# One exponential over two key ranges in a quantised attention with four key ranges

## The chip, the cores and the metric

The program runs on one core of one Trainium2 chip. The metric is the time that the device takes for one execution, in microseconds (us), lower is better.

## What is computed

A block of two gated cross-attention layers with a mixture-of-experts layer behind each, on 800 tokens of width 256, against a context of 8 x 1444 = 11552 rows. The change touches the second cross-attention only. Cut to that, the reference is:

```python
# x: 800 tokens x 256; cond: 11552 rows x 256; H = 16 heads of hd = 16
q = (x @ Wq + bq) * scale;  k, v = split(cond @ Wkv + bkv)
q = _fq_sym(q, axis=-1); k = _fq_sym(k, axis=-1)      # fake int8, scale by row
v = _fq_sym(v, axis=2)
attn = softmax(einsum('bhqd,bhkd->bhqk', q, k))       # over all 11552 keys
attn = _fq_unsigned(attn, axis=-1)                    # fake uint8: round(a / (max/255))
out = einsum('bhqk,bhkd->bhqd', attn, v) @ Wp + bp
```

Every query row sees all 11552 keys. Since the largest probability of a row becomes 255, the kernel computes `exp(s - max + ln 255)`, rounds it to uint8, and divides by the sum of the unrounded values at the end.

## The kernel before

`build_program` runs the stages one after the other: norms, first attention, experts, `kv1` and `q1` (keys, values and queries of the second attention, written to DRAM), `attention1` (line 1451), and the last expert layer. Of the span of 3557.6 us, `attention1` holds some 1370.

**Tiles.** A tile is 128 queries of one head. 16 heads x 6 full tiles give 96 (`NMAIN`); the 32 queries left of each head are put together by fours into 4 more, so `NTILE` is 100. The 11552 keys of a tile are cut into `NR` = 4 ranges g of `RK` = 2888, and each range into two units (1536 and 1352 keys), one for each half of six PSUM banks. So a tile has `NU` = 8 units u0 to u7, where units 2g and 2g+1 make up range g.

**What happens to a unit and a range.** TensorE makes the scores of a unit (L1721, for the left-over tiles L1732, whose keys `kl` are loaded range by range on the SP queue, L1522). VectorE evacuates the unit with its scale into `sc` and takes the row's maximum on the way (L1665). With all eight maxima of tile t there, VectorE forms the largest (L1631) and the bias `ln 255 - max` (L1638). Since VectorE works in the order in which it is given, these stand inside the next tile: the largest of tile t-1 behind u0 of tile t, the bias of tile t-1 behind u1 of tile t. ScalarE then takes the exponential of each range of tile t-1 (L1608), from `sc` to the uint8 buffer `pi`, and sums it into `sums`. SP turns each range by a DMA transpose from `pi` to `pp` (L1536, `turn`), GpSimd (POOL) converts it from uint8 to bf16 into `pt` (L1594), and TensorE multiplies it with the values (L1759), 18 units (`VLAG`) behind the scores. At the end of each head VectorE sums `sums`, inverts it and scales the output (L1642, L1646, L1654).

**Buffers and semaphores.** `sc` is a ring of `NPAIR` = 6 slots, each for one range, so one and a half tiles. Range g of tile t has slot (4t + g) mod 6 and overwrites what was range 4t + g - 6 in the count of all ranges. So ranges 0 and 1 of tile t overwrite ranges 2 and 3 of tile t-2, and ranges 2 and 3 of tile t overwrite ranges 0 and 1 of tile t-1. The count of finished exponentials is the semaphore `exp_done`, which starts at `EXP0` = 6. VectorE waits for it at the first unit of a range:

```python
                    if s == 0:                                   # L1662
                        dve.wait_ge(exp_done, NR * t + g + 1)    # L1663
```

`pi`, `pp` and `pt` have one place for each range. ScalarE therefore waits for `pt_in[g]` (the last tile's transpose of that range has landed), SP for `exp_done` and for POOL's conversion of the last tile, and POOL for the landing and for the values of the last tile (`pv_done`). Each engine and the SP queue work strictly in order. `wait_apart` is a wait that a counter instruction (`passed`) follows, to keep two waits apart.

Of the kernel before, what the change touches and what calls it, by code (L numbers as in the profile page):

```python
# [21 lines left out]
ACT = mybir.ActivationFunctionType  # L22
AX = mybir.AxisListType

P = 128
# [51 lines left out]
def wait_apart(eng, sem, value, passed):  # L77


    eng.wait_ge(sem, value)  # L80
    eng.sem_inc(passed, 1)
# [989 lines left out]
NR = 4  # L1071
RK = B * SE // NR
# [5 lines left out]
QT1 = T // P  # L1078
# [372 lines left out]
def attention1(nc, ident, q_dram, nsq_dram, nsql_dram, k_dram, v_dram, sv_dram, Wp, bp, out):  # L1451
    C = H1 * HD1
    NPAIR = 6
# [6 lines left out]
    with ExitStack() as ctx:  # L1460
        sp = Space(nc, ctx, "a1")
# [10 lines left out]
        sc = sp.sb("sc", [P, NPAIR, RK])  # L1472
        pi = sp.sb("pi", [P, NR, NB * 2 * P], U8)
# [1 line left out]
        pt = sp.sb("pt", [P, NR, NB, 2, P], BF16)  # L1475
        mx = sp.sb("mx", [P, 2, NU])
        nb = sp.sb("nb", [P, 2])
        sums = sp.sb("sums", [P, 3, QT1, NR])
        osc = sp.sb("osc", [P, 2, QT1])
        ao = sp.sb("ao", [P, NT, C])  # L1480
        wp = sp.sb("wp", [P, DC, D])
# [14 lines left out]
        pt_in = [sp.sem(f"pt_in{g}") for g in range(NR)]  # L1496
# [100 lines left out]
        @block.scalar  # L1597
        def _(act):
            act.wait_ge(set_up, 1)
            act.nop().then_inc(exp_done, EXP0)  # L1600

            def exps(tile, t, slot, k, first=False):
                act.wait_ge(bias_done, tile + 1)
                act.wait_ge(o_evac, EVAC0 + slot[1])
                for g in range(NR):
                    if not first:
                        wait_apart(act, pt_in[g], 16 * tile, passed)
                    act.activation(pi[:, g, 0:RK], sc[:, (NR * t + g) % NPAIR, :], ACT.Exp,  # L1608
                                   bias=nb[:, t % 2:t % 2 + 1], scale=1.0,
                                   accum_out=sums[:, slot[0], k, g:g + 1]).then_inc(exp_done, 1)  # L1610

            for t in range(2 * QT1):
                exps(t, t, (t // QT1, 0), t % QT1, first=(t == 0))
            for hp in range(1, H1 // 2):
                for t in range(2 * QT1):
                    exps(hp * (2 * QT1) + t, t, (t // QT1, 2 * hp + t // QT1 - 1), t % QT1)
            for lt in range(NLEFT):
                exps(NMAIN + lt, NMAIN + lt, (2, 0), lt)
# [195 lines left out]
def build_program(nc, a, out):  # L1814

    def dram(name, shape, dt=F32):
        return nc.dram_tensor(name, shape, dt, kind="Internal").ap()

    xa, xb, xc = (dram(f"x_{n}", (T, D)) for n in "abc")
    add0, add1, add2, add3 = (dram(f"add_{n}", (T, D)) for n in range(4))  # L1820
    q_dram = dram("q_int", (H1, 2 * HD1, T), F16)
    nsq_dram, nsql_dram = dram("q_scale", (P, NMAIN)), dram("q_scale_last", (TR, H1))
    k_dram = dram("k_split", (H1, P, RK), F16)
    v_dram = dram("v_int", (H1, P, NR * CH, HD1), BF16)
    sv_dram = dram("v_scale", (H1 * HD1, 1))
    with ExitStack() as ctx:
        sp = Space(nc, ctx, "all")
        ident, ones, xnT = sp.sb("ident", [P, P]), sp.sb("ones", [P, P]), sp.sb("xnT", [P, DC, T])
        constants(nc, ident, ones)
        layer_norm(nc, "ln0", ident, a["x"], None, None, None, xnT)  # L1830
        attention0(nc, ident, ones, xnT, a["ctxT"], a["maskT"], a["Wq0"], a["bq0"], a["Wk0"], a["bk0T"], a["Wv0"],
                   a["bv0T"], a["Wo0"], a["qn_w"], a["kn_w"], add0.rearrange("(b s) d -> b s d", b=B))
        with nc.sbuf_tensor("all_xrow", [P, NT, D], F32) as xrow:
            layer_norm(nc, "ln1", ident, a["x"], add0, a["g_xattn"][0:1, 0:1], xa, xnT, xrow)
            moe0(nc, ident, ones, xnT, xrow, a["gateT0"], a["wi0"], a["wo0"], add1)
        layer_norm(nc, "ln2", ident, xa, add1, a["g_ffn"][0:1, 0:1], xb, xnT)
        kv1(nc, ident, ones, a["ctxT"], a["Wkv1"], a["bkv1"], k_dram, v_dram, sv_dram)
        q1(nc, ident, xnT, a["Wq1"], a["bq1"], q_dram, nsq_dram, nsql_dram)
        attention1(nc, ident, q_dram, nsq_dram, nsql_dram, k_dram, v_dram, sv_dram, a["Wp1"], a["bp1"], add2)
        layer_norm(nc, "ln3", ident, xb, add2, a["g_xattn"][0:1, 1:2], xc, xnT)  # L1840
        moe1(nc, xnT, a["gateT1"], a["Wgu1"], a["Wd1"], add3)
        layer_norm(nc, "end", ident, xc, add3, a["g_ffn"][0:1, 1:2], out, None)
# [39 lines left out]
```

## Time and profile before

| | us |
|---|---|
| median of 3 runs | 3565.56 |
| lowest, highest run | 3559.91, 3572.76 |
| the profiled execution's own time | 3559.31 |
| its span in the profile | 3557.6 |
| L1665, VectorE, 800 evacuations | 1281.7 busy |
| L1608, ScalarE, 400 exponentials | 1076.1 busy |
| L1594, POOL, 400 conversions | 1092.6 busy |

How to read the views. The page cuts the span into 40 slices of 89 us; each digit is an engine's busy share in tenths, PEclk the clock that TensorE was granted, in tenths of 2.4 GHz. A timeline row gives start and duration in us, engine, source line, operation, output<-input and their shapes, and in brackets the idle time ahead of it and who ended that. A row of windows gives: start:end, length, then busy time (and number of instructions) of PE (TensorE), PEld (its weight loads), DVE (VectorE), ACT (ScalarE) and POOL, then the granted clock as a share, the busy share of the DMA engines, and GB/s. A row of groups gives: line, engine, operation, names, shapes, count, then busy us, mean ns of one, and idle us before with who ended it. A row of waits gives who waited <- for whom: us in total, times, longest. Instructions overlap a little at their ends, so starts are compared with starts.

### The profile page before, as it was taken

The page shows a single profiled execution, that of the slowest core. Times are in us where ns is not written, and L with a number is a line of the kernel's source. Part 1 is how long each engine was busy: PE and PEld are TensorE (multiplying, and loading weights), DVE is VectorE, ACT ScalarE, POOL GpSimd, SP SyncE. Part 2 cuts the span into 40 slices and gives each one's busy share as a digit, 9 for nine tenths or more (in the row PEclk, how much of TensorE's full clock was granted, in tenths as well). Part 3 has the DMA queues.
Part 4 walks back from the last instruction along what each step waited for, and adds up shares of the span by engine and source line. Part 5 has one row for each costly group of instructions (what it writes and reads, how often), then busy time and mean ns, then how long its engine had stood idle before and what let it go on. Part 6 is the DMA issues. An engine that isn't in the chain of part 4 may idle for free. (4 is left out here: it accounts for less than half of the span.)

```text
span 3557.6 us, 51152 instructions
## 1 busy us (share of the span) xinstructions
PE 2718.7 (76%) x20104; PEld 1740.0 (49%) x20104; DVE 2559.3 (72%) x3371; ACT 1687.9 (47%) x1661; POOL 1584.7 (45%) x700
## 2 busy tenths in 40 slices
PE   6899999999999948577623766666666666675597
PEld 3566666566666636466521344444444444442354
DVE  6466666666666632288892999999999999994332
ACT  2342423343424300033210788888888888884010
POOL 0122222323232310045412688888888888884000
PEclk9899999999999969799855899999999999995698
DMA  3000000000000023223224777877777877779201
GB/s 120 1 17 2 17 18 2 17 2 18 17 2 1 2 97 118 80 70 82 64 75 91 135 139 138 155 138 139 140 139 138 150 143 138 141 134 204 68 31 50
DMA packets 715358, 287.56 MB, mean 81 GB/s; under 512 B 639454, under 2 KB 696318, under 8 KB 714734
## 3 DMA queue, kind: packets, MB, share of 16 engines
q1 hardware_dynamic: 715118, 284.29, 37.8%
q8 instruction: 159, 2.61, 0.3%
q14 instruction: 81, 0.66, 0.1%
HBM read 101.38 MB, written 25.55 MB: 36 GB/s over the span
## 5 line engine op out<-in xcount | busy, mean ns | idle before, releaser
L1665 DVE CUSTOM_DVE_ANT_0 a_sc<-a_banks,a_sq 128x1536 f32<-128x1536 f32 (+1 forms) x800 | 1281.7, 1645 | 47.1 <-PE a_banks L1732 33.8
L1594 POOL TENSOR_SCALAR a_pt<-a_pp 128x3072 bf16<-128x3072 uint8 x400 | 1092.6, 2751 | 275.6 <-DMA a_pp<-a_pi 254.7
L1608 ACT ACTIVATE a_pi<-a_sc,a_nb 128x2888 uint8<-128x2888 f32 x400 | 1076.1, 2691 | 269.5 <-DVE a_nb L1638 266.5
L1721 PE MATMUL a_banks<-a_kb,a_qb 128*128 128x512 f16 (+1 forms) x2304 | 613.5, 376 | 370.1 <-DVE a_mx L1665 369.5
L309 POOL TENSOR_TENSOR a_big<-a_big 128x2400 f32<-128x2400 f32 x32 | 168.4, 5263 | 913.0 <-ACT a_big L669 913.0
L1759 PEld LDWEIGHTS a_banks<-a_vb,a_pt 128*128 128x128 bf16 x9408 | 372.7, 96 | 210.6 <-DMA a_bpb<-in_bp 34.1
L1721 PEld LDWEIGHTS a_banks<-a_kb,a_qb 128*128 128x128 f16 x2304 | 164.3, 98 | 548.3 <-DVE a_mx L1665 442.6
L1759 PE MATMUL a_banks<-a_vb,a_pt 128*128 128x16 bf16 x9408 | 386.6, 170 | 36.4 <-DMA a_bpb<-in_bp 34.0
L394 PE MATMUL a_banks<-a_QT,a_KT 128*128 128x400 f32 (+1 forms) x768 | 278.0, 514 | 0.9
L531 DVE SCALAR_TENSOR_TENSOR a_big<-a_banks,a_krs,a_mt 128x400 f32<-128x400 f32 (+1 forms) x384 | 241.2, 633 | 43.0 <-PE a_banks L394 31.4
L408 PE MATMUL a_banks<-a_big,a_V 128*128 128x400 f32 (+1 forms) x768 | 270.1, 504 | 0.0
L645 ACT ACTIVATE a_ksq<-a_banks,a_bk 128x512 f32<-128x512 f32 (+1 forms) x96 | 63.5, 662 | 378.9 <-PE a_banks L359 374.4
L566 DVE TENSOR_TENSOR a_big<-a_big,a_banks 128x1600 f32<-128x1600 f32 x96 | 169.0, 1816 | 80.4 <-PE a_banks L427 80.4
L371 PE MATMUL a_banks<-a_wv,a_cx 128*128 128x128 f32 (+1 forms) x1536 | 213.9, 300 | 0.0
L371 PEld LDWEIGHTS a_banks<-a_wv,a_cx 128*128 128x128 f32 (+1 forms) x1536 | 195.8, 202 | 22.8 <-issue 19.9
L408 PEld LDWEIGHTS a_banks<-a_big,a_V 128*128 128x128 f32 (+1 forms) x768 | 143.7, 190 | 121.7 <-issue 19.6
L394 PEld LDWEIGHTS a_banks<-a_QT,a_KT 128*128 128x128 f32 (+1 forms) x768 | 139.6, 189 | 125.3 <-DVE a_big L531 18.5
L675 ACT COPY a_total<-a_banks 128x400 f32<-128x400 f32 x32 | 15.7, 492 | 341.8 <-PE a_banks L415 341.8
L359 PE MATMUL a_banks<-a_cx,a_wk 128*128 128x512 f32 (+1 forms) x384 | 170.2, 581 | 0.5 <-ACT a_QT L627 0.5
L669 ACT ACTIVATE a_big<-a_big 128x1600 f32<-128x1600 f32 x96 | 147.9, 1541 | 12.0 <-DVE a_big L566 11.7
L1206 POOL TENSOR_TENSOR kv_vrow<-kv_vraw,kv_bias 128x512 f32<-128x512 f32 (+1 forms) x48 | 61.6, 1283 | 167.5 <-ACT kv_vraw L1276 167.5
L1240 PE MATMUL kv_kp<-kv_w,kv_ctx 128*128 128x256 f32 (+1 forms) x384 | 116.2, 431 | 23.5 <-DVE kv_kb L1305 9.3
(228 smaller groups left out, 3321.6 us busy)
## 6 DMA issues: line engine op xcount, KB each, us to landing
a_cx<-in_ctxT SPq DMA_DIRECT2D x8, 1444.0 KB, 6.0
a_kb<-k_split SPq DMA_DIRECT2D x16, 722.0 KB, 4.6
a_kl<-k_split SPq DMA_DIRECT2D x16, 722.0 KB, 9.7
kv_ctx<-in_ctxT SPq DMA_DIRECT2D x20, 512.0 KB, 4.2
k_split<-kv_kT SPq DMA_DIRECT2D x80, 128.0 KB, 2.4
m_wi<-in_wi SPq DMA_DIRECT2D x8, 1024.0 KB, 8.5
m_wo<-in_wo SPq DMA_DIRECT2D x8, 1024.0 KB, 10.8
a_pp<-a_pi SPq DMA_TRANSPOSE x400, 3.7
```

Of the source, the lines that this page charges most:

```text
L309: pool.tensor_tensor(tmp[:, :, :], pT[:, 0:6, :], pT[:, 6:12, :], ALU.add).then_inc(sum_own, 1)
L359: mm = pe.matmul(bank[3 + i][:, 0:w], wk[:, k, g * HD:(g + 1) * HD], cx[:, b % 2, k, at:at + w], start=(k == 0), stop=(k == DC - 1))
L371: mm = pe.matmul(bank[j][0:n, i * HD:(i + 1) * HD], cx[:, b % 2, k, c * P:c * P + n], wv[:, k, g * HD:(g + 1) * HD], start=(k == 0), stop= ...
L394: pe.matmul(bank[c % 3][0:n, 0:W], KT[:, c * P:c * P + n], QT[:, G * g:G * (g + 1), b * S:(b + 1) * S], start=True, stop=True).then_inc(s_ ...
L408: mm = pe.matmul(OB[:, 0:W], V[0:n, s % 2, c, :], pT[0:n, c, :], start=(c == 0), stop=(c == KC - 1))
L531: dve.scalar_tensor_tensor(out=sc[0:n, c, :].rearrange("p (h q) -> p h q", h=G), in0=bank[c % 3][0:n, 0:W].rearrange("p (h q) -> p h q", h=G),
L566: dve.tensor_tensor(pT[:, at, :], sc[:, at, :], MB[:, 0:W].unsqueeze(1).to_broadcast([P, THIRD, W]), ALU.add).then_inc(sub_done, 1)
L1594: pool.tensor_scalar(pt[:, g], pp[:, g].bitcast(U8).rearrange("p b (q s) -> p b s q", s=2), 1.0, 0.0, ALU.mult, ALU.add).then_inc(conv_don ...
L1608: act.activation(pi[:, g, 0:RK], sc[:, (NR * t + g) % NPAIR, :], ACT.Exp, bias=nb[:, t % 2:t % 2 + 1], scale=1.0, accum_out=sums[:, slot[0 ...
L1665: dve.tensor_tensor_reduce(sc[:, (NR * t + g) % NPAIR, UAT[s]:UAT[s] + w], flat[:, s * 3 * BANK:s * 3 * BANK + w], sq[:, t:t + 1].to_broad ...
L1721: mm = pe.matmul(psum[:, b, 0:w], qb[:, par, g, qt * P:(qt + 1) * P], kb[:, par, at:at + w], start=True, stop=True)
L1759: mm = pe.matmul(to, pt[0:rows, g, blk, c, :], values(g * CH + 2 * blk + c)[0:rows], start=(u == 0 and k == 0), stop=(u == NU - 1 and k == ...
```

## The change

ScalarE now takes the exponential of two ranges at once: ranges 0 and 1, then 2 and 3, each 2 x 2888 = 5776 elements, from two neighbouring slots of `sc` to two rows of `pi`. Slots stay neighbours, as 4t + g is even for even g and the ring has six. Ahead of each it waits for the landing of both ranges' transposes. Its end raises `exp_done` by two. The sum goes over both ranges into one entry, so `sums` has two entries for a tile in place of four. All other engines' programs, and the values for which they wait, stay as they are.

```diff
-        sums = sp.sb("sums", [P, 3, QT1, NR])
+        sums = sp.sb("sums", [P, 3, QT1, NR // 2])
...
             def exps(tile, t, slot, k, first=False):
                 act.wait_ge(bias_done, tile + 1)
                 act.wait_ge(o_evac, EVAC0 + slot[1])
-                for g in range(NR):
+                for g in range(0, NR, 2):
                     if not first:
                         wait_apart(act, pt_in[g], 16 * tile, passed)
-                    act.activation(pi[:, g, 0:RK], sc[:, (NR * t + g) % NPAIR, :], ACT.Exp,
+                        wait_apart(act, pt_in[g + 1], 16 * tile, passed)
+                    at = (NR * t + g) % NPAIR
+                    act.activation(pi[:, g:g + 2, 0:RK], sc[:, at:at + 2, :], ACT.Exp,
                                    bias=nb[:, t % 2:t % 2 + 1], scale=1.0,
-                                   accum_out=sums[:, slot[0], k, g:g + 1]).then_inc(exp_done, 1)
+                                   accum_out=sums[:, slot[0], k, g // 2:g // 2 + 1]).then_inc(exp_done, 2)
```

## Rows read from the trace of the kernel before

**Rows 1.** Page, part 2: 40 slices of 89 us, VectorE, ScalarE, granted clock.

```profile
DVE  6466666666666632288892999999999999994332
ACT  2342423343424300033210788888888888884010
...
PEclk9899999999999969799855899999999999995698
```

**Rows 2.** One window, the attention's main stretch: us, busy time and instructions by engine.

```profile
1985.00:3184.50 1199.50, 833.14 (x11238) 515.37 (x11238) 1199.50 (x1726) 1014.85 (x749) 1019.49 (x374) 1.00 0.77 141
```

**Rows 3.** Timeline, VectorE, one tile: start us, duration us, engine, line, operation, shapes.

```profile
2403.43 0.14 DVE L1638 TENSOR_SCALAR a_nb<-a_top 128x1 f32<-128x1 f32 x1
...
2406.65 1.74 DVE L1665 CUSTOM_DVE_ANT_0 a_sc<-a_banks,a_sq 128x1536 f32<-128x1536 f32 x1
...
2412.98 1.74 DVE L1665 CUSTOM_DVE_ANT_0 a_sc<-a_banks,a_sq 128x1536 f32<-128x1536 f32 x1
...
2416.21 0.14 DVE L1638 TENSOR_SCALAR a_nb<-a_top 128x1 f32<-128x1 f32 x1
```

**Rows 4.** Timeline, ScalarE, the same tile; idle time before in brackets.

```profile
2403.71 2.70 ACT L1608 ACTIVATE a_pi<-a_sc,a_nb 128x2888 uint8<-128x2888 f32 x1 [1.93 <-DVE a_nb L1638]
...
2406.41 2.69 ACT L1608 ACTIVATE a_pi<-a_sc,a_nb 128x2888 uint8<-128x2888 f32 x1
...
2416.49 2.70 ACT L1608 ACTIVATE a_pi<-a_sc,a_nb 128x2888 uint8<-128x2888 f32 x1 [1.93 <-DVE a_nb L1638]
```

**Rows 5.** Timeline, all engines, the last exponential and VectorE behind it.

```profile
3282.57 2.69 ACT L1608 ACTIVATE a_pi<-a_sc,a_nb 128x2888 uint8<-128x2888 f32 x1
...
3285.39 0.17 DVE L1642 TENSOR_REDUCE a_osc<-a_sums 128x4 f32<-128x16 f32 x1 [11.03 <-ACT a_pi L1608]
```

**Rows 6.** Timeline, all engines, a tile that also finishes a head.

```profile
2442.06 2.70 ACT L1608 ACTIVATE a_pi<-a_sc,a_nb 128x2888 uint8<-128x2888 f32 x1 [1.93 <-DVE a_nb L1638]
...
2445.19 1.70 DVE L1665 CUSTOM_DVE_ANT_0 a_sc<-a_banks,a_sq 128x1536 f32<-128x1536 f32 x1
```

**Rows 7.** Groups by form, ScalarE, whole span: busy us, mean ns, idle before.

```profile
L669 ACT ACTIVATE a_big<-a_big 128x1600 f32<-128x1600 f32 x96 | 147.9, 1541 | 12.0 <-DVE a_big L566 11.7
...
L621 ACT ACTIVATE a_qst<-a_qst 128x16 f32<-128x16 f32 x6 | 1.3, 216 | 21.9 <-DVE a_qst L501 21.9
```

**Rows 8.** One line's instructions (L1536) and groups of the main stretch (L1594).

```profile
DMA to landing us min/median/max: 3.6/3.7/11.9
...
L1594 POOL TENSOR_SCALAR a_pt<-a_pp 128x3072 bf16<-128x3072 uint8 x374 | 1021.2, 2752 | 181.0 <-DMA a_pp<-a_pi 165.1 <-PE a_banks L1759 13.2 <-issue 1.8
```

**Rows 9.** Timeline, all engines, the first tiles.

```profile
1965.84 0.15 DVE L1638 TENSOR_SCALAR a_nb<-a_top 128x1 f32<-128x1 f32 x1
...
1966.03 2.70 ACT L1608 ACTIVATE a_pi<-a_sc,a_nb 128x2888 uint8<-128x2888 f32 x1 [35.72 <-DVE a_nb L1638]
...
1969.47 1.76 DVE L1665 CUSTOM_DVE_ANT_0 a_sc<-a_banks,a_sq 128x1536 f32<-128x1536 f32 x1 [0.18 <-PE a_banks L1721]
```

**Rows 10.** Window of the left-over tiles, and the list of waits.

```profile
3184.50:3283.50 99.00, 64.32 (x806) 30.00 (x806) 52.45 (x77) 52.85 (x41) 52.73 (x20) 0.50 0.99 197
...
DVE a_sc L1665 <- PE a_banks L1732: 33.8, 14, 11.7
```

**Rows 11.** Timeline, TensorE, values and the next scores.

```profile
2407.36 0.54 PE L1759 MATMUL a_banks<-a_vb,a_pt 128*128 128x16 bf16 x12
2408.46 0.82 PE L1721 MATMUL a_banks<-a_kb,a_qb 128*128 128x512 f16 x3 [0.56 <-DVE a_mx L1665]
```

**Rows 12.** Windows in the first attention, clock is third from the end.

```profile
191.01:194.42 3.41, 3.23 (x29) 3.04 (x28) 3.38 (x3) 3.41 (x5) 0.00 (x0) 1.00 0.02 5
194.42:197.83 3.41, 3.41 (x17) 2.75 (x16) 0.30 (x3) 2.96 (x4) 2.07 (x1) 0.50 0.00 0
```

**Rows 13.** Timeline, VectorE, half clock with values between the scores.

```profile
1979.58 0.15 DVE L1638 TENSOR_SCALAR a_nb<-a_top 128x1 f32<-128x1 f32 x1
...
1983.21 1.76 DVE L1665 CUSTOM_DVE_ANT_0 a_sc<-a_banks,a_sq 128x1536 f32<-128x1536 f32 x1 [0.18 <-PE a_banks L1721]
```
## The prediction

> **What bounds the kernel now.** I read the page's shares and slices first, then the stretch of the second attention as one window, then one tile of it in time order on each engine. The change touches only `attention1`, so only slices 21 to 37 of the page matter: there VectorE shows 9 tenths or more in nearly every slice, with TensorE's granted clock at full [rows 1]. Taken as one window, the main stretch of 1199.5 us has VectorE busy for all 1199.5, ScalarE for 1014.9 and POOL for 1019.5 [rows 2]. So VectorE sets the pace, and ScalarE, which the change edits, is not full. In time order one tile costs VectorE 12.78 us, bias to bias (2416.21 - 2403.43) [rows 3]. ScalarE's four exponentials begin 0.28 us after the bias instruction starts, follow each other every 2.70 us (2406.41 - 2403.71), and ScalarE then stands idle for 1.93 us [rows 4].
>
> What decides here is a ring, and how much slack it has. I call the eight evacuations of a tile u0 to u7; u4 is the first of key range 2. The six-slot buffer `sc` makes u4 of tile t overwrite the slot of range 0 of tile t-1, so L1663 waits for that exponential. And that exponential can't start earlier, since its bias is only issued behind u1 of tile t. In the rows the exponential starts at 2403.71 and u4 at 2406.65, 2.94 us later [rows 3, 4]. How soon could u4 have started? At the end of the stage VectorE does wait for ScalarE: exponential at 3282.57, VectorE's next instruction at 3285.39, 2.82 us after [rows 5]. So u4 has 0.12 us of slack. I followed this distance through all tiles: of the 93 tiles from 3 to 95, 78 have 0.11 to 0.13 us, and the 15 that also finish a head (an extra sum and a reciprocal between u2 and u4) have 0.31, one of them being 3.13 us from start to start [rows 6].
>
> **The change, part by part.** (1) Two exponentials of 2888 elements become one of 5776. The trace has no such size. Two ACTIVATE forms from SBUF to SBUF give the slope: 1600 elements in 1541 ns, 16 in 216 ns, (1541 - 216)/1584 = 0.836 ns an element [rows 7]. The pair then takes 2.70 + 2888 x 0.836 = 2.70 + 2.41 = 5.11 us. The bounds: 2.70 more if nothing of the fixed part is saved; I take 2.41, because both rows are the same kind of instruction on the same memory. A lower bound is hard to justify below 2.4, as the slope holds over two quite different functions.
>
> (2) `exp_done` rises by two at the end of the pair. u4 needs range 0 only, but now gets it with range 1: its earliest start goes from 2.82 to 5.23 us behind the start of the exponential. Behind u4 on VectorE's own queue stand u5 to u7, u0, the maximum, u1 and the next bias, so all of it shifts, and ScalarE's next start with it. The new ring: 5.23 us to u4, then from u4 to the next exponential as before, 2416.49 - 2406.65 = 9.84 us; together 15.07 against 12.78, that is 2.41 - 0.12 = 2.29 us more a tile. That it repeats in every tile, and isn't caught up, is because the ring holds nothing with room: VectorE has no idle time in it.
>
> (3) The other waits of the ring buffer. u0 of the next tile needs range 2, at 2403.71 + 3 x 2.69 + 0.13 = 2411.91 before, against a start at 2412.98 [rows 3]. Now pair 1 ends at 2403.71 + 2 x 5.11 + 0.13 = 2414.06, but u0 itself moves to 2415.27: 1.2 us of room, no cost. u2 and u6 find theirs released already. The bias wait of L1637 looks two tiles back: nothing.
>
> (4) The waits that ScalarE gains (range 1's transpose ahead of pair 0, range 3's ahead of pair 1) look one tile back; what is queued behind them is the exponential alone. Range 1 of a tile is turned within the next 7 us or so of its pair's end, and is asked for 10 us after that end: nothing. The transposes on SP's queue now come in twos. Landing takes 3.7 us in the median [rows 8]; I estimate the second of two at 6 us after the pair ends. POOL's conversion of range 0 (2.75 us [rows 8]) then ends at 5.2 + 3.8 + 2.8 = 11.8 us after the exponential's start. TensorE asks for it behind u0 of the tile after next: -3.5 + 15.07 + 1.7 + 0.8 = 14.0. Room 2.2 us, against 2.35 before. I cost it at nothing; if a head's load (every sixth tile) eats this cover, it is up to 3 us for each of 16 heads.
>
> (5) `sums` holds half the entries: the reduction of 128x24 becomes 128x12, under 0.02 us for each of 17. Nothing.
>
> (6) The ends. Tiles 1 and 2 run at the lower clock with more room: 3.44 us in tile 1 [rows 9], slack 0.62, and 0.52 in tile 2, so 1.79 + 1.89 = 3.7 us. The four left-over tiles are paced by the loads of `kl`, not by VectorE: 52.5 us busy of 99, DMA share 0.99, and 33.8 us of waits on L1732 [rows 10]. Tile 96 has slack 0.68 and loses 1.7; the later u4s have 4.9 us and more, which covers 2.41. But a `kl` load is queued on SP behind the transpose of range 0, now 2.4 us later, at two of the tiles: +5 us, between 0 and 12. Tail: pair 1 ends 0.6 us earlier, its first transpose starts later: +1, between -1 and +3.
>
> (7) TensorE's clock. The stall leaves TensorE idle. Now its values end at 2407.90 and its next scores start at 2408.46, 0.56 us [rows 11]; with the stall in between it is 2.85 us in every tile. In the first attention, 2.75 us of one-column products (L381, inside the first window of the rows) is followed by a stretch at half clock, 1.2 GHz [rows 12]. So short falls are likely. Their price is small: at the lower level with values in between, VectorE waits 0.18 us for a pair of evacuations [rows 13]. I take 40 tiles x 0.2 = 8 us; bounds 0 and, at half clock throughout, tile 1's pace of 1979.58 - 1965.84 = 13.74 us [rows 9, 13]: (13.74 - 12.78) x 96 less what falls under the stall, about 77 us.
>
> The sum: 78 x 2.29 + 15 x 2.10 = 178.6 + 31.5 = 210.1; + 3.7 + 1.7 + 5 + 1 + 8 = 229.5 us. Against the profiled execution's own 3559.3 us that is 3788.8; the median of the runs shown is 6.3 us above it, so 3795 us, +6.4%.
>
> One rule speaks directly against the change, and the row that bears on it is ScalarE's 1.93 us of idle time in each tile. The Trainium skill (Perfetto Trace Analysis, Optimizing Scalar/DVE Operations) says that grouping into larger operations helps throughput if the engine is saturated, and that where Scalar or Vector isn't saturated but causes bubbles on another engine, breaking instructions up may let work finish sooner. By its first half the sum would be a gain, by its second a loss; the rows put this kernel under the second.
>
> **The rivals.** (A) *ScalarE is the bound after all*, and the saved fixed part is won: two pairs save 2 x 0.29 us a tile, 100 tiles, -58 us, 3507 us. The place is L1608, and it decides if the chain of four exponentials, not the ring through u4, closes the period. For it: u4's slack is only 0.12 us. Against it: 1.93 us idle before each tile's first exponential [rows 4]. Chance 1%. In the Trainium skill (same section) this is what grouping brings when the engine is saturated.
> (B) *No stall*: the pair is so quick that u4 still finds its slot free. It decides at a pair of 2.70 + 0.12 = 2.82 us, 0.04 ns for an added element; the slope says 0.836. Or the semaphore lets u4 past earlier than I count. Time 3566 us, no change. 2%.
> (C) *No fixed part is saved* (the pair 5.40): 93 x 0.29 = 27 us more, 3822 us. For it: two-row patterns are nowhere in these rows. 7%.
> (D) *The clock stays at 1.2 GHz* through most of the stage, the 2.85 us gap each time undoing it: 3795 + 69 = 3864 us. For it: rows 12. Against: before and after the gap TensorE is as dense as now, and now it has the full clock. 8%.
> (E) *Values come late*: paired transposes and head loads hold conversion up, and TensorE's queue holds the scores behind it: 16 x 3 = 48, 3843 us. POOL waited 165 us for transposes already [rows 8], though most of it was room. 5%.
>
> **How the numbers follow.** The forecast, the ring through u4 at 2.3 us a tile, has 77%: 3795 us. Its unknown costs (kl 0 to 12, tail, clock 0 to some 25, the slope) span 3770 to 3825, and C and most of E lie within 3850. The range 3768 to 3850 leaves out A, B, D and the far part of E, some 13%. About 0.3% is what a measurement of this kernel can tell from no change. Faster 1%, within 2%, slower 97%.
>
> **What would show it.** In the profile after: L1608 with 200 instructions of about 5.1 us; L1665 with some 220 us of idle time released by ScalarE at L1608, some 2.3 us at each u4 and none at u0, u2, u6; a bias-to-bias distance of 15.07 us; ScalarE's idle time near 15.07 - 10.2 = 4.9 us a tile; TensorE's busy time unchanged. If the waits stand at u0, step 3 is wrong; if they are released by TensorE, step 7 or E; if the pair takes 5.4 us, C. The prediction fails outright if VectorE isn't seen waiting for ScalarE at all.

## The result and the profile after

The change makes the kernel slower: 3826.06 us median (3819.95 to 3832.24, 4 runs) against 3568.82 (3559.91 to 3572.76, 4 runs), a ratio of 1.0725 with a 95% interval of 1.0696 to 1.0753. The forecast was 3795 us, range 3768 to 3850. In the profiled executions it is 3819.95 against 3559.31 us, 260.6 us more.

The page of the changed kernel, engine slices and the three groups of the ring:

```profile
span 3818.2 us, 50752 instructions
...
DVE  6566666666666323888748888888888888885332
ACT  2333333333333010332036666666666666664110
...
PEclk9899999999999697997558888888888888885699
...
L1667 DVE CUSTOM_DVE_ANT_0 a_sc<-a_banks,a_sq 128x1536 f32<-128x1536 f32 (+1 forms) x800 | 1300.7, 1658 | 289.4 <-ACT a_pi L1610 222.1
L1594 POOL TENSOR_SCALAR a_pt<-a_pp 128x3072 bf16<-128x3072 uint8 x400 | 1092.1, 2754 | 539.3 <-DMA a_pp<-a_pi 527.7
L1610 ACT ACTIVATE a_pi<-a_sc,a_nb 128x5776 uint8<-128x5776 f32 x200 | 1020.2, 5101 | 550.4 <-DVE a_nb L1640 539.6
```

Two lines are longer than before, so L1608 is now L1610, L1638 is L1640, L1665 is L1667. VectorE, at 9 tenths before [rows 1], has 8; ScalarE's exponentials are 56 us cheaper in total and its waits for the bias twice as long; TensorE's granted clock, full before, is 8 tenths. The new line is 222.1 us in which VectorE waits for ScalarE.

One tile in time order, all engines, one stretch of the changed kernel (answers to [rows 3, 4, 11]):

```profile
2414.63 1.76 DVE L1667 CUSTOM_DVE_ANT_0 a_sc<-a_banks,a_sq 128x1536 f32<-128x1536 f32 x1 [0.25 <-PE a_banks L1723]
...
2417.87 0.15 DVE L1640 TENSOR_SCALAR a_nb<-a_top 128x1 f32<-128x1 f32 x1
...
2418.25 5.11 ACT L1610 ACTIVATE a_pi<-a_sc,a_nb 128x5776 uint8<-128x5776 f32 x1 [5.22 <-DVE a_nb L1640]
...
2421.23 0.74 PE L1723 MATMUL a_banks<-a_kb,a_qb 128*128 128x512 f16 x3 [0.38 <-DVE a_mx L1667]
...
2421.81 0.54 PE L1761 MATMUL a_banks<-a_vb,a_pt 128*128 128x16 bf16 x12
...
2423.36 5.09 ACT L1610 ACTIVATE a_pi<-a_sc,a_nb 128x5776 uint8<-128x5776 f32 x1
2423.49 1.76 DVE L1667 CUSTOM_DVE_ANT_0 a_sc<-a_banks,a_sq 128x1536 f32<-128x1536 f32 x1 [2.31 <-ACT a_pi L1610]
```

The first row is u0, which waits 0.25 us for TensorE. The last row is u4: 2.31 us idle, released by ScalarE, 5.24 us behind the start of the exponential. The pair takes 5.11 us.

Who waited for whom at L1667, and two windows (columns as in the section on the profile before): the main stretch, and 6.8 us behind one stall.

```profile
  ACT a_pi L1610: 222.1, 97
  PE a_banks L1734: 35.5, 13
  PE a_banks L1723: 30.5, 121
```

```profile
1985.00:3430.00 1445.00, 970.39 (x11125) 553.50 (x11125) 1210.32 (x1715) 954.70 (x372) 1011.65 (x371) 0.83 0.62 116
...
2410.70:2417.50 6.80, 6.27 (x57) 3.15 (x54) 6.55 (x10) 2.33 (x2) 5.39 (x2) 0.51 0.89 169
```

Against 1.00 in [rows 2], the granted clock is 0.83 on average, and not at one level: behind the stall it is at 1.2 GHz, 0.51 in this window. L1723 now makes VectorE wait 121 times over the whole stage, against 9 before. In tiles 3 to 95 it is 63 waits at u0 and 52 at u6 of over 0.1 us, and none before. Each of the 115 ends while the clock is at 1.2 GHz, or at most 0.3 us after.

I measured periods from bias to bias. From tile 2's bias to tile 95's, 93 tiles, they sum to 1193.6 us before and 1448.7 after: 255.1 of the 260.6 us. The shortest period is 15.19 us, the mean 15.58, where I had forecast 15.07 plus a little for the clock. So the stall explains most, and two smaller things are in the rest, which the experiments take apart: bias to exponential is 0.38 us here and 0.28 before, and something adds 0.39 us on average to the shortest period.

### The profile page after: what moved, and what is told of

The parts are those of the page before. It is cut to its first block and busy times, and to the rows that moved or that the text cites. A ratio compares the mean times of both kernels' runs of the same rounds, so it can differ in the third digit from the quotient of the medians.

```text
span 3818.2 us, 50752 instructions
## 1 busy us (share of the span) xinstructions
PE 2862.1 (75%) x20104; PEld 1781.5 (47%) x20104; DVE 2579.8 (68%) x3371; ACT 1631.9 (43%) x1261; POOL 1584.5 (41%) x700
## 5 line engine op out<-in xcount | busy, mean ns | idle before, releaser
L1667 DVE CUSTOM_DVE_ANT_0 a_sc<-a_banks,a_sq 128x1536 f32<-128x1536 f32 (+1 forms) x800 | 1300.7, 1658 | 289.4 <-ACT a_pi L1610 222.1
L1594 POOL TENSOR_SCALAR a_pt<-a_pp 128x3072 bf16<-128x3072 uint8 x400 | 1092.1, 2754 | 539.3 <-DMA a_pp<-a_pi 527.7
L1610 ACT ACTIVATE a_pi<-a_sc,a_nb 128x5776 uint8<-128x5776 f32 x200 | 1020.2, 5101 | 550.4 <-DVE a_nb L1640 539.6
L1723 PE MATMUL a_banks<-a_kb,a_qb 128*128 128x512 f16 (+1 forms) x2304 | 773.3, 456 | 488.4 <-DVE a_mx L1667 479.3
L1761 PEld LDWEIGHTS a_banks<-a_vb,a_pt 128*128 128x128 bf16 x9408 | 404.8, 101 | 280.2 <-issue 126.6
L1723 PEld LDWEIGHTS a_banks<-a_kb,a_qb 128*128 128x128 f16 x2304 | 184.0, 107 | 697.8 <-DVE a_mx L1667 552.5
L1761 PE MATMUL a_banks<-a_vb,a_pt 128*128 128x16 bf16 x9408 | 403.3, 173 | 34.6 <-DMA a_bpb<-in_bp 34.6
```

Of the source, the lines that this page charges most:

```text
L1594: pool.tensor_scalar(pt[:, g], pp[:, g].bitcast(U8).rearrange("p b (q s) -> p b s q", s=2), 1.0, 0.0, ALU.mult, ALU.add).then_inc(conv_don ...
L1610: act.activation(pi[:, g:g + 2, 0:RK], sc[:, at:at + 2, :], ACT.Exp, bias=nb[:, t % 2:t % 2 + 1], scale=1.0, accum_out=sums[:, slot[0], k, ...
L1667: dve.tensor_tensor_reduce(sc[:, (NR * t + g) % NPAIR, UAT[s]:UAT[s] + w], flat[:, s * 3 * BANK:s * 3 * BANK + w], sq[:, t:t + 1].to_broad ...
L1723: mm = pe.matmul(psum[:, b, 0:w], qb[:, par, g, qt * P:(qt + 1) * P], kb[:, par, at:at + w], start=True, stop=True)
L1761: mm = pe.matmul(to, pt[0:rows, g, blk, c, :], values(g * CH + 2 * blk + c)[0:rows], start=(u == 0 and k == 0), stop=(u == NU - 1 and k == ...
```

## Experiments

Each is a change to the changed kernel, if not said otherwise. All compute the full result. The time of before that each is held against was 3563 to 3568 us.

**1. The landing waits ahead of the bias wait.**

```diff
+                if not first:
+                    wait_apart(act, pt_in[0], 16 * tile, passed)
+                    wait_apart(act, pt_in[1], 16 * tile, passed)
                 act.wait_ge(bias_done, tile + 1)
...
-                    if not first:
+                    if g and not first:
```

> The changed kernel, with ScalarE's two landing waits for ranges 0 and 1 placed ahead of its wait for the bias, so that they are over while it is idle. Theory T1 (a part of the tile period that I didn't forecast is the serial cost of the wait-and-count pairs that stand between the bias and the first exponential): from the start of the bias to the start of the exponential it took 0.19 us with none of them, 0.29 with one, 0.39 with two; so the distance falls to 0.19 us, the shortest tile period from 15.19 to 14.99 us, and the time by 0.20 x 97 = 19 us, from 3826 to about 3807. Rival T1' (the 0.39 us comes from ScalarE having been idle for longer): the distance stays 0.39 and the time stays 3826 within its spread.

Measured: 3804.17 us (3802.43 to 3806.67), ratio to before 1.0675 (1.0659 to 1.0691): 22 us less than the changed kernel. The pair of rows, VectorE and then ScalarE of this run:

```profile
2494.88 0.15 DVE L1643 TENSOR_SCALAR a_nb<-a_top 128x1 f32<-128x1 f32 x1
...
2500.35 1.76 DVE L1670 CUSTOM_DVE_ANT_0 a_sc<-a_banks,a_sq 128x1536 f32<-128x1536 f32 x1 [2.16 <-ACT a_pi L1613]
```

```profile
2495.11 5.11 ACT L1613 ACTIVATE a_pi<-a_sc,a_nb 128x5776 uint8<-128x5776 f32 x1 [5.01 <-DVE a_nb L1643]
```

The distance is now 0.23 us, not the 0.19 of the very first tile, but 0.15 less than the 0.38 of the changed kernel, though ScalarE has been idle as long (5.01 against 5.22 us). So the waits are a serial cost, and T1' falls. They were met long before; what costs is passing through them. The shortest period is 15.04 us (14.99 expected), 0.15 less, which is 14 us over the 93 tiles. The other part of the 22 us goes with the clock, which was at 1.2 GHz for less of the time here (0.86 on average against 0.83; 50 waits at u0 against 63); that the new place of the waits caused this is not shown.

**2. TensorE's gap partly filled.** The extra scores write the same values to the same banks, before the unit is reported.

```diff
+                    if t < NMAIN and u in (4, 5):
+                        pe.wait_ge(a_done, DONE0 + NU * t + u - 1)
+                        for _ in range(u - 3):
+                            unit(u)
                     scores(unit, t, u)
```

> The changed kernel, with the scores of unit 4 made twice and those of unit 5 three times in the 96 full tiles, before they are reported as ready; both have time to spare in the stall. Theory T2 (the rest of the excess, 0.39 us a tile over the shortest period, is TensorE at 1.2 GHz behind its idle gap: waits at u0 and u6): TensorE's gap falls from 2.85 to some 1.25 us, the granted clock of the main stretch rises from 0.83 to near 1.00, VectorE's waits for TensorE at u0 and u6 vanish, the mean tile period falls from 15.58 to about 15.2 us and the time by some 33 us, to 3793. Rival T2' (the waits come from the values being late behind paired transposes, or from the order on TensorE): the waits stay or grow by the added work, and the time is 3826 or more.

Measured: 3811.19 us (3808.5 to 3813.78), 15 us less, not 33. The gap was still 1.70 us and the clock 0.92. The waits for TensorE at u6 fell from 56 tiles to 5, those at u0 from 69 to 51 (of all 100 tiles; the kernel before has 6 of each, all outside tiles 3 to 95); mean period 15.34. More work and less time speak for the clock, but the waits at u0 left the question open, so I came back to it (run 7).

**3 and 4. Each half of the change alone.**

```diff
-                for g in range(0, NR, 2):
+                for k3, (g, n) in enumerate(((0, 2), (2, 1), (3, 1))):   # run 3
+                for k3, (g, n) in enumerate(((0, 1), (1, 1), (2, 2))):   # run 4
```

> Half of the change: ranges 0 and 1 in one exponential, 2 and 3 each in its own. Theory T (the ring through u4, which waits for range 0 of the tile before): all of the loss is here; period as in the changed kernel, u4 5.24 us behind the exponential, time 3826 within 10 us. Rival R (each long exponential costs a like amount, by its length or its later transposes): half of the 257 us, about 3697.

> The other half: ranges 0 and 1 each in their own exponential, 2 and 3 in one. Theory T: u4 is free again, and the next slot that comes late is range 2's, for which u0 of the next tile waits: 2.69 x 2 + 5.10 + 0.13 = 10.61 us behind the first exponential; with 3.23 us from u0 to the bias and 0.29 to the next exponential the period is 14.13 us, the stall 1.35 us and stands at u0, not at u4; 95 x 1.35 = 128 us more than before, 3697, and up to 30 more if the clock falls as well, so 3697 to 3727. Rival R1 (only a late range 0 costs, u0 has room enough as I forecast for the whole change): 3569, the time of before. The rival R of the first half expects 3697 too; it is told apart by the other half and by where the stall stands.

Measured: ranges 0 and 1 paired 3819.57 us (3815.99 to 3831.32), ranges 2 and 3 paired 3684.64 (3679.84 to 3690.86), ratio 1.034 (1.0323 to 1.0356). With the first half the stall is that of the whole change. Its list of waits:

```profile
DVE a_sc L1667 <- ACT a_pi L1610: 221.8, 97, 3.4
```

With the second half VectorE's rows are:

```profile
2503.23 0.15 DVE L1640 TENSOR_SCALAR a_nb<-a_top 128x1 f32<-128x1 f32 x1
...
2511.29 1.56 DVE L1667 CUSTOM_DVE_ANT_0 a_sc<-a_banks,a_sq 128x1352 f32<-128x1352 f32 x1
...
2514.12 1.76 DVE L1667 CUSTOM_DVE_ANT_0 a_sc<-a_banks,a_sq 128x1536 f32<-128x1536 f32 x1 [1.26 <-ACT a_pi L1610]
...
2517.36 0.15 DVE L1640 TENSOR_SCALAR a_nb<-a_top 128x1 f32<-128x1 f32 x1
```

The stall has moved to u0 (the evacuation ahead of the maximum). The period, 2517.36 - 2503.23, is 14.13 us, as worked out. The time is 12 us under 3697; some 5 of them are the extra of the 15 tiles that finish a head, which now hides inside the stall, and the rest was not traced. The clock fell here too, to 0.84 in the window of [rows 2], and VectorE waited for TensorE at u4 in 45 of the 93 tiles; yet the mean period is 14.14 us, and the 30 us that I had allowed for the clock did not come. These waits stand ahead of the stall at u0 and only shorten it, whereas in the whole change those at u6 and u0 stand behind the stall at u4, on the way to the next bias. The two halves cost 253 and 118 us and the whole 257: not a sum, but the later of two arrivals. Rival R falls, and R1 too: the room that I found at u0 for the whole change is there only because u4 has stalled already.

**5 and 6. Slack put into the ring.** The maximum and the bias go right behind the tile's own last evacuation; run 6 does the same to the kernel before.

```diff
-                    if u == 0 and t:
-                        largest(t - 1)
-                    if u == 1 and t:
-                        bias(t - 1)
...
                     if head is not None and u == 4:
                         outputs(*head)
+                largest(t)
+                bias(t)
```

> The changed kernel, with the maximum and the bias of a tile right behind its own last evacuation, no longer behind u0 and u1 of the next tile: the exponentials start 3.2 us earlier against VectorE's row of evacuations. Theory T (the pair costs only what it makes u4 wait in the ring; nothing else in it costs): u4 comes 0.07 + 1.68 + 1.48 + 1.68 + 1.48 = 6.39 us after the bias, its slot is free after 0.39 + 5.24 = 5.63 us, so the stall at u4 is gone. VectorE pays for waiting on its own last result, some 0.12 us ahead of the maximum and 0.20 us ahead of the bias as at the last tile of before, less the 0.07 hidden before: 0.25 us a tile, period 13.03, time 3566 + 24 = 3590 within 10. TensorE keeps the full clock. Rival R (the longer instruction, later sums or transposes in twos cost by themselves): the time stays well above that, 3650 or more.

> The kernel before, with the same early maximum and bias: what the move costs without pairs. Theory T: VectorE paces both, so the same 3590 us, and the two agree within 8 us: with slack in the ring the pair is worth nothing and costs nothing. Rival R: pairs lose against singles here too, by tens of us.

Measured: pairs 3618.6 us (3610.49 to 3623.78), ratio 1.0144 (1.012 to 1.0169); singles 3615.72 (3614.73 to 3626.3), ratio 1.0145 (1.0123 to 1.0168). The pair's own cost is gone: in the 93 tiles VectorE never waits for ScalarE, and the two agree within 3 us. So with room in the ring there is nothing in the long exponential, the joint sum or the twin transposes that costs by itself. But both are 26 to 29 us above my number. The shortest period is 13.09 us (13.03 expected), the mean 13.43 and 13.45. TensorE's row with pairs, where u2's scores wait for u0:

```profile
2525.56 0.82 PE L1718 MATMUL a_banks<-a_kb,a_qb 128*128 128x512 f16 x3 [1.00 <-DVE a_mx L1667]
```

A gap of 1.00 us, and the same window as in [rows 2] has the clock at 0.84:

```profile
1985.00:3184.50 1199.50, 908.16 (x10687) 525.78 (x10686) 1176.11 (x1651) 917.88 (x357) 975.11 (x359) 0.84 0.73 135
```

**7 and 8. The gap filled further, and both extras together.**

```diff
+                    if 0 < t < NMAIN and u in (4, 5):
+                        pe.wait_ge(a_done, DONE0 + NU * t + u - 1)
+                        for _ in range(u - 3):
+                            unit(u)
+                    if t < NMAIN and u == 5 and NU * t + u >= VLAG:
+                        value_piece(NU * t + u - VLAG)
+                        unit(u)
+                        scores(unit, t, u)
+                        continue
```

> A second filling of TensorE's gap, as the first left a gap of 1.70 us and the clock at 1.2 GHz for 231 of 1405 us (488 in the changed kernel): scores of unit 4 twice; those of unit 5 twice, then the values, then twice more before they are reported. The gap in the stall falls to some 0.9 us. Theory T2 (0.39 us a tile above the shortest period is the clock): next to no time at 1.2 GHz in the main stretch, waits for TensorE at u0 and u6 gone, mean period some 15.24 us, time 3826 - 31 = 3795 us. Rival T2' (the waits at u0, which the first filling left at 51 of 69, have another cause): they stay, the period stays near 15.34 and the time near the first filling's 3811.

> The same filling together with the landing waits ahead of the bias wait. If both extras are separate parts of the period, they add up: 3795 - 20 = 3775 us, and what is left over the time before is the bare slot stall. If one hides the other, the time stays near 3795.

Measured: 3793.47 us (3787.34 to 3798.95), ratio 1.0642 (1.0616 to 1.0668); and with the waits first 3773.96 (3771.87 to 3776.14), ratio 1.0582 (1.0563 to 1.0601). TensorE and the window of run 7:

```profile
2504.03 1.31 PE L1723 MATMUL a_banks<-a_kb,a_qb 128*128 128x512 f16 x6
2506.36 0.82 PE L1723 MATMUL a_banks<-a_kb,a_qb 128*128 128x512 f16 x3 [1.02 <-DVE a_mx L1667]
```

```profile
1985.00:3184.50 1199.50, 885.19 (x10422) 516.43 (x10420) 1019.42 (x1460) 811.29 (x317) 859.77 (x315) 1.00 0.63 119
```

The clock is back at 1.00, the stall at u4 is nearly unchanged (VectorE's waits for ScalarE are 219.5 us in all, against 222.1), and the waits for TensorE at u0 and u6 stand at 6 and 5 tiles, against 6 and 6 in the kernel before. Mean period 15.21 us. T2' falls. The two extras are separate and add up.

**9. The early bias with the gap filled.** On run 5, the scores of unit 1 twice.

```diff
+                    if 0 < t < NMAIN and u == 1:
+                        pe.wait_ge(a_done, DONE0 + NU * t + u - 1)
+                        unit(u)
                     scores(unit, t, u)
```

> The pairs with the early bias (3618.6 us, 25 to 30 more than I expected), with the scores of unit 1 made twice in the 95 full tiles behind the first, which fills the 1.00 us gap that TensorE has there. Theory T2 (what was left over was the clock again: 518 of 1405 us at 1.2 GHz although the gap was only 1.00 us): the clock stays at 2.4 GHz, the waits for TensorE at u4 (54) and u6 (42) vanish, the mean period falls from 13.43 to some 13.15 us and the time by 93 x 0.28 = 26 us to about 3592. Rival (pairs or the early bias cost by themselves, for instance through later transposes): 3618 or more.

Measured: 3590.67 us (3587.51 to 3597.23), ratio 1.0073 (1.0048 to 1.0098), mean period 13.15:

```profile
1985.00:3184.50 1199.50, 863.79 (x11215) 530.23 (x11216) 1192.39 (x1688) 938.91 (x365) 994.06 (x365) 1.00 0.76 138
```

So the 28 us were the clock, and no wait for TensorE is left in the 93 tiles. (The 518 us at 1.2 GHz in the expectation take in the left-over tiles, where this run and the kernel before are at 1.2 GHz as well; in the window of [rows 2], run 5 has 382.) What is left over before, some 27 us, is what VectorE pays for waiting on its own maximum and bias:

```profile
2213.02 1.56 DVE L1667 CUSTOM_DVE_ANT_0 a_sc<-a_banks,a_sq 128x1352 f32<-128x1352 f32 x1
...
2214.63 0.16 DVE L1633 TENSOR_REDUCE a_top<-a_mx 128x1 f32<-128x8 f32 x1
2214.82 0.15 DVE L1640 TENSOR_SCALAR a_nb<-a_top 128x1 f32<-128x1 f32 x1
2214.94 1.76 DVE L1667 CUSTOM_DVE_ANT_0 a_sc<-a_banks,a_sq 128x1536 f32<-128x1536 f32 x1
```

From u7 to the next u0 it is 1.92 us, where an evacuation of this length is otherwise followed after 1.49: 0.43 us for the two, which cost 0.12 a tile in their old places. The difference, 0.31 us, is that of the shortest periods, 13.09 - 12.78. No run is faster than the kernel before: VectorE paced that one, and none takes work from it.

## Why the prediction came out as it did

The ring through u4, the way and the range held; of the sum of 229.5 us the clock's term was well off, and the terms of the gained waits and of the ends by a little. The misses were mostly to one side: 3826 us lies just above the 3770 to 3825 that the forecast's own terms could reach, and inside the range because that had room for rivals C and E, which did not come true. The signs were half right: no wait of u0, u2 or u6 for ScalarE, as written, but waits of u0 and u6 for TensorE, which the prediction names as the sign against step 7. The 255.1 us of the 93 tiles come apart by runs 7 and 8: with both extras taken away 1401.3 - 1193.6 = 207.7 us remain; the waits that stand in the way add 1414.3 - 1401.3 = 13.0; the clock adds 1448.7 - 1414.3 = 34.4. With the 5.4 of tiles 1 and 2, the 2.2 of the left-over tiles, -0.7 for the tail and -1.4 for the stages around, that is the 260.6 us.

- **Step 1, the pair.** 5.11 us forecast, 5.11 and 5.09 measured (5101 ns mean). The slope from two other lines of ScalarE held; rival C falls. The Trainium skill (ScalarE: Activation LUTs, What ACT_TABLE_LOAD costs) gives 280 ns and 0.833 ns an element for an activation with a pointer as bias; an estimate from it is 5.09 us for 5776 elements, and the trace agrees with 5101 ns.
- **Step 2, the ring through u4.** 210.1 us forecast for these tiles, 207.7 left in run 8; the forecast held before's 0.28 us from bias to exponential, run 8 has 0.24, which is 4 us of difference, so the step was 2 us too low. u4 came 5.23 to 5.24 us behind the exponential, as worked out from the one place where VectorE had waited for ScalarE [rows 5].
- **Step 3, u0 and the other slots.** No wait for ScalarE there in the whole change; run 4 shows that this was the u4 stall's doing, and where the room would have ended.
- **Step 4, the gained waits.** Here the step failed: I priced them by when they are met, at nothing, and they are met in time. But an instruction stream passes them one by one behind the bias. That is 0.10 us a tile for the one pair of wait and count added (0.38 against 0.28), some 9 us; the other 4 of the 13.0 stood in the kernel before already and so are in step 2. The rest of the step held: POOL's conversions held TensorE up for 0.8 us in all, so rival E falls.
- **Step 5**, the halved sums: nothing seen, in line with it.
- **Step 6, the ends.** Tiles 1 and 2: 5.4 us in place of 3.7, of which 1.3 is ScalarE's table load. It stood in idle time before and now comes behind the first bias; I hadn't looked at it. Left-over tiles: 2.2 us in place of 1.7 + 5; tail -0.7 in place of +1. Why the `kl` loads cost less than I assumed was not looked into.
- **Step 7, the clock.** The gap was forecast at 2.85 us and is 2.96. The price was mis-sized: 8 us forecast, 34.4 measured. I took 40 tiles with one wait of 0.2 us. In fact the clock falls at every one of the 93 stalls, between 0.2 us before its end and 3.2 us after, and stays at 1.2 GHz for 5.4 us on average, and VectorE waits 63 times at u0 and 52 at u6. Each wait also costs more than its idle time: with 0.25 us idle at 2414.63 the evacuation starts 0.33 us later than it would behind its predecessor, since the overlap of 0.08 us is lost too. On average u0 starts 1.76 us behind u7 with such a wait and 1.49 without. An estimate from this, 115 x 0.27, is 31 of the 34.4 us; this is also more than the 25 us that I had given the clock as its upper bound in the spread. Rival D was half true: a third of the main stretch is at 1.2 GHz, not most of it.

Rivals A and B fall with the 222 us of stall. The rule of the Trainium skill (Perfetto Trace Analysis, Optimizing Scalar/DVE Operations) on grouping and breaking up, named in the prediction, pointed the right way: ScalarE was not saturated, and the 56 us that it was spared became idle time. But it speaks of an engine that causes gaps on others, and before the change ScalarE caused none in the main stretch; the grouping made them, 222.1 us.

## What to carry to other kernels

Where a buffer ring is shared by two engines, price a merged instruction by whoever waits for its first part: find the waiting instruction, measure how long ago its release was, and add what the merge delays it by. A slack of 0.12 us in a 12.78 us period meant that an added 2.41 us went almost whole into every tile, although ScalarE was idle for 15% of it. Waits that are long met still cost if they stand between the last arrival and the instruction; put them ahead of the wait for that last arrival. And a stall on one engine can lower the clock of another: here that added 34 us to 208.

## What the runs showed that I had not expected

- TensorE's clock stood at 2.4 GHz through all 1199.5 us of before, with several gaps in each tile, nearly all of 0.3 to 0.7 us, and one single gap of 0.94. With one gap of 1.00 us in each tile (runs 5 and 6) it stood at 1.2 GHz for about a third of the time (0.84), though TensorE shows 908 of 1199.5 us busy; that this is more than the 833 of before is partly because its products take longer at 1.2 GHz. Yet in run 7 a gap of 1.02 us left it at 1.00, with more scores ahead of it. So the length of the gap alone doesn't decide; what does was not tried.
- A wait that is already met, with the count behind it, costs ScalarE about 0.10 us on the way from the bias to the exponential (0.19, 0.29 and 0.39 us for none, one and two of them; 0.23 us with both ahead of the bias).
- Filling a stall with repeated, useless products made the kernel 33 us faster.
